# Token mixing of a recurrent stage moved to GpSimd, with one matmul for each mixed projection

## The diff under test

GpSimd makes the difference of each token to the one before, scales it by the mixing columns and adds the token, for keys, values and the second receptance; each of the three projections is then one matmul. VectorE mixes the first receptance and the hidden layer from the same differences, in place of a ScalarE pass and a VectorE pass. Numerator, denominator and quotient go from VectorE to GpSimd. The copy of the keys goes; running maximum and exponents read PSUM, and the rows have 64 elements, not 65. The norm weights are applied in `normal1` and `normal2`. The weights are loaded once, without scaling. Some waits are new, and period and places of all steps are other ones.

```diff
-    TURNS, PERIOD = NL * NT, 17.9
+    TURNS, PERIOD = NL * NT, 15.2
...
+            def difference1(m):
...
+                pool.tensor_tensor(step1[:], hp1[:, :, 0:S], hp1[:, :, 1:S1], ALU.subtract).then_inc(stepped1, 1)
+            def scale_kv(m):
...
+                pool.tensor_tensor(kv[:], step1[:].rearrange("p (o b) t -> p o (b t)", o=1).to_broadcast([P, 2, CT]),
+                                   along(told[:, l, 0:2]).to_broadcast([P, 2, CT]), ALU.mult).then_inc(kv_scaled, 1)
+            def mix_kv(m):
...
+                pool.tensor_tensor(kv4, kv4, hp1[:, :, 1:S1].rearrange("p (o b) t -> p o b t", o=1).to_broadcast([P, 2, NB, S]),
+                                   ALU.add).then_inc(kv_mixed, 1)
+            def numerator(m):
...
+                pool.tensor_tensor(flat(gv[:])[:, :, 1:S], flat(gv[:])[:, :, 1:S], num[:, :, 0:S - 1], ALU.add).then_inc(top, 1)
+            def denominator(m):
...
+                pool.tensor_tensor(flat(dn[:])[:, :, 1:S], ex[:, 0, :, 1:S], den[:, :, 0:S - 1], ALU.add).then_inc(low, 1)
+            def quotient(m):
...
+                pool.tensor_tensor(gv[:], gv[:], tokens(dl[:]), ALU.mult).then_inc(wkv, 1)
+            def difference2(m):
...
+                pool.tensor_tensor(step2[:], hp2[:, :, 0:S], hp2[:, :, 1:S1], ALU.subtract).then_inc(stepped2, 1)
+            def scale_r2(m):
...
+                pool.tensor_tensor(flat(rmix2[:]), step2[:], cold[:, l, 1:2].rearrange("p (j o) -> p j o", o=1)
+                                   .to_broadcast([P, NB, S]), ALU.mult).then_inc(r2_scaled, 1)
+            def mix_r2(m):
...
+                pool.tensor_tensor(flat(rmix2[:]), flat(rmix2[:]), hp2[:, :, 1:S1], ALU.add).then_inc(r2_mixed, 1)
+            staggered(TURNS, PERIOD, (13.3, difference1), (17.7, scale_kv), (18.2, mix_kv), (35.1, numerator),
+                      (33.1, denominator), (36.4, quotient), (50.9, difference2), (56.3, scale_r2), (56.4, mix_r2))
...
-                pe.matmul(ps[:, bank, :], now[:, 3 * l + j, :], hp1[:, :, 1:S1], start=True, stop=False)
-                return pe.matmul(ps[:, bank, :], old[:, 3 * l + j, :], hp1[:, :, 0:S], start=False, stop=True)
...
+                pe.matmul(ps[:, 2, :], wkvr[:, 3 * at(m)[0], :], kv[:, 0, :], start=True, stop=True).then_inc(k_mm, 1)
...
+                pe.matmul(ps[:, 3, :], wkvr[:, 3 * at(m)[0] + 1, :], kv[:, 1, :], start=True, stop=True).then_inc(v_mm, 1)
...
-                pe.matmul(ps[:, 7, :], rnow[:, l, :], hp2[:, :, 1:S1], start=True, stop=False)
-                pe.matmul(ps[:, 7, :], rold[:, l, :], hp2[:, :, 0:S], start=False, stop=True).then_inc(rr_mm, 1)
+                pe.matmul(ps[:, 7, :], wr2[:, l, :], rmix2[:], start=True, stop=True).then_inc(rr_mm, 1)
...
-                act.activation(flat(rmix[:]), hp1[:, :, 1:S1], ACT.Identity, scale=tnow[:, l, 2:3]).then_inc(half_rmix, 1)
-                act.activation(kk[:, :, 1:S1], flat(ps[:, 2, :]), ACT.Copy).then_inc(kc, 1)
-                act.activation(flat(mix[:]), hp2[:, :, 1:S1], ACT.Identity, scale=cnow[:, l, 0:1]).then_inc(half_mix, 1)
...
+                dve.scalar_tensor_tensor(hp1[:, :, 1:S1], flat(xw[:, c]), col[:, l, 0:1], flat(rsa[:]), ALU.mult, ALU.mult) \
+                    .then_inc(h1, 1)
...
+                dve.scalar_tensor_tensor(flat(rmix[:]), step1[:], told[:, l, 2:3], hp1[:, :, 1:S1], ALU.mult, ALU.add) \
+                    .then_inc(rmixed, 1)
...
+                dve.tensor_tensor_scan(tokens(mm[:]), tokens(decay[:, at(m)[0], :, :]), ps[:, 2, :], LOW, ALU.add, ALU.max) \
...
+                dve.scalar_tensor_tensor(ex[:, 1, :, 1:S], mm[:, :, 0:S - 1], rate[:, l:l + 1], mm[:, :, 1:S], ALU.add, ALU.subtract)
+                dve.tensor_tensor(ex[:, 2, :, 1:S], flat(ps[:, 2, :])[:, :, 1:S], mm[:, :, 1:S], ALU.subtract).then_inc(ab_arg, 1)
...
+                dve.tensor_tensor_scan(tokens(den[:]), tokens(ex[:, 1, :, :]), tokens(ex[:, 2, :, :]), 0.0, ALU.mult, ALU.add) \
...
+                dve.tensor_tensor_scan(tokens(num[:]), tokens(ex[:, 1, :, :]), tokens(bv[:]), 0.0, ALU.mult, ALU.add) \
...
-                dve.tensor_tensor(flat(gv[:]), flat(gv[:]), num[:, :, 0:S], ALU.add).then_inc(top, 1)
-                dve.tensor_tensor(flat(dn[:]), ex[:, 0, :, 1:S1], den[:, :, 0:S], ALU.add).then_inc(low, 1)
-                dve.tensor_tensor(gv[:], gv[:], dn[:], ALU.mult).then_inc(wkv, 1)
...
+                dve.scalar_tensor_tensor(flat(mix[:]), step2[:], cold[:, l, 0:1], hp2[:, :, 1:S1], ALU.mult, ALU.add) \
```

More of the change, by code:

```diff
@@ L1650, in rwkv @@
-        rate, decay = s.sb("rate", [P, NL]), s.sb("decay", [P, NL, NB, S1])
+        told, cold = s.sb("told", [P, NL, 3]), s.sb("cold", [P, NL, 2])
+        rate, decay = s.sb("rate", [P, NL]), s.sb("decay", [P, NL, NB, S])
         wo_mean, lnf, endw = s.sb("wo_mean", [P, NL]), s.sb("lnf", [P, 1]), s.sb("endw", [P, P])
         sqa, rsa, sqb, rsb = (s.sb(x, [P, CT]) for x in ("sqa", "rsa", "sqb", "rsb"))
-        hp1, hp2, kk, mm, bv, num, den = (s.sb(x, [P, NB, S1]) for x in ("hp1", "hp2", "kk", "mm", "bv", "num", "den"))
@@ L1654, in rwkv @@
-        ex = s.sb("ex", [P, 3, NB, S1])
-        gv, dn, er, er2, mix, rmix = (s.sb(x, [P, CT]) for x in ("gv", "dn", "er", "er2", "mix", "rmix"))
+        hp1, hp2 = s.sb("hp1", [P, NB, S1]), s.sb("hp2", [P, NB, S1])
+        mm, num, den, dl = (s.sb(x, [P, NB, S]) for x in ("mm", "num", "den", "dl"))
+        ex, bv = s.sb("ex", [P, 3, NB, S]), s.sb("bv", [P, NB, S])
+        gv, dn, er, er2, mix, rmix, rmix2 = (s.sb(x, [P, CT]) for x in ("gv", "dn", "er", "er2", "mix", "rmix", "rmix2"))
+        step1, step2, kv = s.sb("step1", [P, NB, S]), s.sb("step2", [P, NB, S]), s.sb("kv", [P, 2, CT])
@@ L1656, in rwkv @@
         rl = s.sb("rl", [P, FT, CT])
         ps = s.psum("ps")[0]
[L1658 to L1661, removed]
+        col_loaded, wo_loaded, w_loaded, w_steps, rate_exp, ready, c_mm, entered = (s.sem(x) for x in (
+            "col_loaded", "wo_loaded", "w_loaded", "w_steps", "rate_exp", "ready", "c_mm", "entered"))
@@ L1662, in rwkv @@
+        sq1, var1_mm, ln1, rs1, h1, k_mm, v_mm, r_mm, rc, er_exp, er_ready, mx = (s.sem(x) for x in (
+            "sq1", "var1_mm", "ln1", "rs1", "h1", "k_mm", "v_mm", "r_mm", "rc", "er_exp", "er_ready", "mx"))
         ab_arg, ab_ready, g_raw, g_arg, g_ready, bv_ready, den_ready, num_ready, gv_ready, top, low, low_r = (
@@ L1664, in rwkv @@
                                "gv_ready", "top", "low", "low_r"))
-        ln_low, rec, wkv, o_mm, xc2, sq2, var2_mm, ln2, rs2, h2, half_mix, mixed = (s.sem(x) for x in (
-            "ln_low", "rec", "wkv", "o_mm", "xc2", "sq2", "var2_mm", "ln2", "rs2", "h2", "half_mix", "mixed"))
-        half_rmix, rmixed = s.sem("half_rmix"), s.sem("rmixed")
+        ln_low, rec, wkv, o_mm, xc2, sq2, var2_mm, ln2, rs2, h2, mixed = (s.sem(x) for x in (
+            "ln_low", "rec", "wkv", "o_mm", "xc2", "sq2", "var2_mm", "ln2", "rs2", "h2", "mixed"))
+        stepped1, kv_scaled, kv_mixed, rmixed, stepped2, r2_scaled, r2_mixed = (s.sem(x) for x in (
+            "stepped1", "kv_scaled", "kv_mixed", "rmixed", "stepped2", "r2_scaled", "r2_mixed"))
         kka_mm, kkb_mm, rr_mm, relu, sr, vv_mm, rrc, er2_exp, er2_ln, er2_ready, z, z_mm, xc3 = (s.sem(x) for x in (
@@ L1674, in rwkv @@
         xres, center, avg, eps = k["x"], k["center"], k["avg"], k["eps5"]
-        LOADS = 18
+        LOADS = 2 * NL + 2
         def at(m):
@@ L1682, in flat, with tokens @@
             return t.rearrange("p (b t) -> p b t", t=S)
+        def tokens(t):
+            return t.rearrange("p b t -> p (b t)")
         esq, ehs = [rl[:, 0, :], rl[:, 1, :]], [rl[:, 2, :], rl[:, 3, :]]
@@ L1689, in _ @@
             wkvro, cols = d["L2_attn_wkvro"], d["L2_attn_col"]
[L1690 to L1696, removed]
+            sp.dma_start(col[:], cols.rearrange("l p j -> p l j")).then_inc(col_loaded, 16)
+            sp.dma_start(lnf[:], d["L2_attn_lnf"]).then_inc(col_loaded, 16)
+            sp.dma_start(wo[:], wkvro[:, :, 3, :].rearrange("l p o -> p l o")).then_inc(wo_loaded, 16)
+            for l in range(NL):
+                sp.dma_start(wkvr[:, 3 * l:3 * l + 3, :], wkvro[l, :, 0:3, :]).then_inc(w_loaded, 16)
+            sp.dma_start(wr2[:], wkvro[:, :, 4, :].rearrange("l p o -> p l o")).then_inc(w_loaded, 16)
             sp.dma_start(wck[:], d["L2_attn_wck"].rearrange("l p f -> p l f")).then_inc(w_loaded, 16)
@@ L1699, in _, with along @@
                 sp.dma_start(wcv[:, l, :, :], d["L2_attn_wcv"][l].rearrange("(a p) o -> p a o", p=P)).then_inc(w_loaded, 16)
+        @block.gpsimd
+        def _(pool):
+            pool.wait_ge(ready, 1)
+            def along(part):
+                return part.rearrange("p (j o) -> p j o", o=1)
+            def difference1(m):
+                pool.wait_ge(h1, m + 1)
+                if m:
+                    pool.wait_ge(kv_scaled, m)
+                    pool.wait_ge(rmixed, m)
```

(181 more changed lines are left out.)

33 lines of the change are left out of this document (4 added, 29 removed).

## The computation

```python
for l in range(4):
    h = layer_norm(x, ln1_w[l])
    prev = time_shift(h)                 # the token before; zero ahead of the first
    k = (h * tm_mix_k[l] + prev * (1 - tm_mix_k[l])) @ tm_k_w[l].T
    v = (h * tm_mix_v[l] + prev * (1 - tm_mix_v[l])) @ tm_v_w[l].T
    r = sigmoid((h * tm_mix_r[l] + prev * (1 - tm_mix_r[l])) @ tm_r_w[l].T)
    x = x + (r * wkv_scan(k, v, time_decay[l], time_first[l])) @ tm_o_w[l].T
    h = layer_norm(x, ln2_w[l])
    prev = time_shift(h)
    kk = (h * cm_mix_k[l] + prev * (1 - cm_mix_k[l])) @ cm_k_w[l].T
    vv = square(relu(kk)) @ cm_v_w[l].T
    rr = sigmoid((h * cm_mix_r[l] + prev * (1 - cm_mix_r[l])) @ cm_r_w[l].T)
    x = x + rr * vv
x = layernorm(x_in + layer_norm(x, lnf_w))
```

## Where the time went without the edit

| | |
|---|---|
| median of 3 runs | 5414.7 us (5412.59 to 5421.2) |
| profiled execution | 5419.36 us, span 5417.5 us |
| busy, whole span | PE 4650.8, ACT 3207.2, DVE 3531.0, POOL 1242.0 us |
| 2400 to 2600 us, inside the stage | PE 200.00, DVE 186.20, ACT 177.77, POOL 0.00 us; granted clock 1.00 |
| one 128x512 MATMUL record of the stage | 592 ns |

### Profiler output for the unedited kernel

How to read it: one execution, slowest core, us unless ns; L and a number is a source line. 1 busy time by engine, 2 the same in 40 slices (tenths; PEclk the granted TensorE clock), 3 DMA queues, 4 the chain that set the end, 5 groups by cost and what they waited for, 6 DMA issues and landing times. The chain is left out here.

```text
span 5417.5 us, 103282 instructions
## 1 busy us (share of the span) xinstructions
PE 4650.8 (86%) x39189; PEld 2986.3 (55%) x39189; DVE 3531.0 (65%) x5370; ACT 3207.2 (59%) x5889; POOL 1242.0 (23%) x940
## 2 busy tenths in 40 slices
PE   6989978889968886999999996657778989999887
PEld 4667646556656664344444432445555656777664
DVE  5867767557763334999999973353226986666647
ACT  5867767466663333888888874352226874444356
POOL 1112134111106660000000000116551111222327
PEclk9999989899989998999999998779998999999999
DMA  2000000000021113000000000121112000000110
GB/s 75 2 4 2 2 5 1 4 11 2 2 68 43 43 42 99 1 0 1 1 1 0 1 0 13 47 68 42 41 45 63 2 14 1 2 2 1 50 50 32
DMA packets 121972, 119.55 MB, mean 22 GB/s; under 512 B 19104, under 2 KB 104096, under 8 KB 119712
## 3 DMA queue, kind: packets, MB, share of 16 engines
q1 hardware_dynamic: 104096, 77.38, 4.6%
q0 software_dynamic: 17408, 35.69, 2.4%
HBM read 82.60 MB, written 30.41 MB: 21 GB/s over the span
## 5 line engine op out<-in xcount | busy, mean ns | idle before, releaser
L1352 PE MATMUL L_ffn_ps<-L_ffn_down,L_ffn_mT 128*128 x1904 | 281.0, 289 | 168.8 <-ACT L_ffn_mT L1435 85.9
L1352 PEld LDWEIGHTS L_ffn_ps<-L_ffn_down,L_ffn_mT 128*128 128x128 f32 x1904 | 246.1, 196 | 319.6 <-issue 309.8
L1292 POOL DMA_INDIRECT L_ffn_xg<-L_ffn_xrows,L_ffn_take x272 | 264.5, 972 | 332.4 <-DVE L_ffn_take L1576 249.7
L2185 POOL COPY L_xattn_c<-main_ctx 128x512 f32 x16 | 9.8, 611 | 1410.5 <-DVEq L2251 1274.5
L1298 POOL DMA_INDIRECT L_ffn_yrows<-L_ffn_yo,L_ffn_put x272 | 266.3, 979 | 268.9 <-DVE L_ffn_yo L1600 114.6
L1435 ACT ACTIVATE L_ffn_mT<-L_ffn_ps 128x512 f32<-128x512 f32 x136 | 81.2, 597 | 330.2 <-remote 174.0
L1334 PE MATMUL L_ffn_ps<-L_ffn_up,L_ffn_xT 128*128 x544 | 258.6, 558 | 4.1 <-issue 3.6
L1754 PE MATMUL L_attn_ps<-L_attn_mix,L_attn_wck 128*128 128x512 f32 x512 | 240.7, 592 | 1.9 <-ACT L_attn_rl L1895 1.9
L1770 PE MATMUL L_attn_ps<-L_attn_rl,L_attn_wcv 128*128 128x512 f32 x512 | 240.9, 593 | 0.5 <-ACT L_attn_rl L1899 0.5
L268 POOL TENSOR_TENSOR L_attn_Kbd<-L_attn_Kt,main_head_of_row 128x1024 f32<-128x1024 f32 x64 | 121.3, 1895 | 498.8 <-ACT L_attn_Kt L406 498.8
L268 POOL TENSOR_TENSOR L_xattn_Kbd<-L_xattn_Kt,main_head_of_row 128x1024 f32<-128x1024 f32 x64 | 126.4, 1975 | 471.7 <-ACT L_xattn_Kt L406 471.7
(11 more groups left out here) (619 smaller groups left out, 13486.5 us busy)
## 6 DMA issues: line engine op xcount, KB each, us to landing
L_ffn_row_hot<-L_ffn_yrows SPq DMA_DIRECT2D x32, 256.0 KB, 2.9
L_ffn_col_hot<-L_ffn_yrows SPq DMA_DIRECT2D x32, 256.0 KB, 3.4
L_ffn_w<-in_L_ffn_e_W SPq DMA_DIRECT2D x32, 256.0 KB, 4.8
L_ffn_xrows<-L_ffn_xtok SPq DMA_DIRECT2D x42, 192.0 KB, 2.4
L_ffn_xg<-L_ffn_xrows,L_ffn_take POOLq DMA_INDIRECT x272
L_ffn_yrows<-L_ffn_yo,L_ffn_put POOLq DMA_INDIRECT x272
main_x<-in_xT SPq DMA_DIRECT2D x4, 1024.0 KB, 11.0
main_ctx<-in_ctxT SPq DMA_DIRECT2D x4, 1024.0 KB, 13.0
```

Of the source, the lines that this page charges most:

```text
L1292: pool.indirect_dma_start(xg[t % RING][:], None, xrows, bass.IndirectOffsetOnAxis(ap=take[:, t:t + 1], axis=0)) \
L1352: g = pe.matmul(ps[1][:, 3, 0:P], mT[u][0:rows[a], a * P:(a + 1) * P], down[0:rows[a], bass.ds(at + a * P, P)], start=(a == 0), stop=(a == ...
```

## Measured

Run time went up by 1.1%.

| | before | after |
|---|---|---|
| median | 5413.57 us (6 runs) | 5474.22 us (6 runs) |
| range | 5411.02 to 5421.20 | 5465.93 to 5482.48 |
| ratio | | 1.0110, 95% interval 1.0097 to 1.0123 |
| profiled execution | 5419.36 us, span 5417.5 | 5487.65 us, span 5485.8 |
| busy, PE / DVE / ACT / POOL | 4650.8 / 3531.0 / 3207.2 / 1242.0 | 4585.0 / 3662.0 / 3110.8 / 2126.5 |

A forecast was written before the change was run, and what follows sets the result against it. TensorE bounded the old 16.3 us turn; now GpSimd's 12.9 us, VectorE's 5.5 and 1.2 of waiting add to 19.6. Over 64 turns that costs about 210 us, less 10 at the start: 5610 us, range 5460 to 5710.

The forecast's parts named there:

- the exclusion: In each turn, VectorE instructions with two SBUF inputs and GpSimd instructions exclude each other, so their times add to 18.4 us.
- TensorE bounds the stage: TensorE is busy for all of 200 us; three of 19 matmuls fewer make its turn 13.7 us, from 16.3.
- the size of the turn: One turn of the stage was to take 19.6 us in place of 16.3, costing about 210 us over 64 turns.
- The way of the sum: Per turn, 12.9 us of GpSimd, 5.5 of VectorE and 1.2 of both waiting for data were added to 19.6 us.
- The term that was most off: Some 1.2 us a turn in which both GpSimd and VectorE wait for data, an estimate.
- GpSimd's work: Nine new GpSimd instructions a turn were to take 12.9 us.
- VectorE's term: Eight VectorE instructions a turn with two SBUF inputs: six at 0.55 us and two scans at double, 5.5 us.
- The rival: Exclusion seldom bites, GpSimd's 12.9 us hides beside TensorE, turns take about 14.2 us: 5275 us; chance of faster 0.22.
- The start: The shorter start before the stage's turns was to give back some 10 us.

## Looking back

### Why the prediction named the right cause and the wrong size

The forecast was slower, 5610 us, 195 us over the time before; measured were 61 us. The time lay in the range of 5460 to 5710 us, 14 us from its lower end, but the change is less than a third of the forecast.

**The main cause of the slowdown: the exclusion, as forecast.** In these runs a VectorE instruction with two SBUF inputs and a GpSimd instruction that reads SBUF shut each other out, and the change put nine of the latter into every turn, beside eight of the former. With all nine replaced by fills of about the same total time, and the same signals, order and waits on other engines, the kernel took 5299.82 us, 0.980 of the kernel before, where the changed one takes 1.011 of it. The exclusion thus costs the changed kernel some 170 us (174 by the medians, 166 by the two ratios) and turns a gain of 109 us into a loss of 61. The converse holds as well: additions on GpSimd that nobody waits for made the old kernel 227 us slower, and fills with the same busy time of GpSimd, 133 us of 200, only 18 us. The Trainium skill, "SBUF — State Buffer", section "Who interferes with whom", says that such a VectorE instruction contends with a GpSimd instruction that reads SBUF and not with one that only writes it; these two runs agree, at 227 and 18 us.

**TensorE bounds the stage, and the change takes three of 19 matmuls from it: right, and no longer what counted.** TensorE fell from 200.00 to 169.40 us busy of 200. VectorE became the busy engine, at 197.58 us, but a good part of that is standing. Against its own unblocked rows (means of 2300 to 3000 us), one turn's scan of the numerator lost 1.89 us (3.11 against 1.22), the hidden layer's mix 0.78, the first norm 0.36, an exponent 0.32, the clamp 0.28, the second norm 0.19 and a sum 0.08: 3.9 us. All but the clamp have two SBUF inputs; the clamp took as long beside fills, 0.70 us, so its 0.28 us is not of this cause. Dropped instructions gave VectorE only some 2 us. The turn went from 16.19 to 17.20 us.

**The step that failed: the size of the turn.** The forecast added 12.9 us of GpSimd, 5.5 us of VectorE's two-input instructions, and 1.2 us in which neither works, to 19.6 us. Measured were 17.2. The way of the sum held: over 2300 to 3000 us of the timelines, a GpSimd instruction or one of the eight VectorE instructions was in progress for 98.8% of the time. The term that was most off is the last: 0.2 us of a turn had neither, where 1.2 us had been put in with no row behind it. That is 1.0 of the 2.4 us. Another 0.8 is GpSimd's work: its nine instructions take 12.1 us at their shortest, since the two differences and the smaller scaling take 1.04 us, the addition over 1024 elements 2.16 us and the last mix 1.17 us, where 1.27, 0.95, 2.49 and 1.27 had been put in. The remaining 0.6 us would be VectorE's term, 4.9 us in place of 5.5. It fits the edges of neighbours that overlap: the numerator, for one, began on GpSimd inside a VectorE sum of 0.66 us and lost 0.30 us only. That last split is arithmetic, not a test. The turn was put 14% too long, but the stage pays only what goes beyond the old 16.2 us, 1.0 us and not 3.3, so the cost came out three times too large.

**The sum itself was no exact model.** When the slowest scan took one input from PSUM, it fell from 3.11 to 1.22 us as the exclusion says, but the kernel took 5456.26 us, 18 us less than the changed kernel by the medians and 9 us by the ratios, not the 69 to 119 us expected. Ahead of the very next instruction, the sum with the receptance, VectorE then idled 1.0 us a turn for ScalarE's logarithm, and the sum stood behind GpSimd's numerator for another 1.0 us. A second wait was hidden under the first. Which loop through GpSimd, TensorE and ScalarE holds that logarithm back was read from a timeline only in part and is left open.

**The rival, a turn of 14.2 us and 5275 us if the exclusion seldom bites: well sized, with the wrong condition.** With GpSimd's work replaced by fills the turn was 14.6 us and the time 5299.82 us. But in the changed kernel the exclusion bites in nearly every turn: the numerator's scan took 3.1 us in 63 of 64. (The rival's own terms, with the 10 us of the start, give 5271 us and not 5275.)

**The start** came 9.4 us earlier, against 10 forecast.

### What to carry to other kernels

Work moved to an idle GpSimd isn't free for VectorE when GpSimd's instructions read SBUF and VectorE's have two SBUF inputs: look in the old trace for one VectorE product of two SBUF tiles that overlaps a GpSimd instruction, and price the whole plan with it. Here that found the cause and the sign, but added up to three times the cost. VectorE instructions with one of two inputs in PSUM ran beside GpSimd unhindered here (a scan took 1.22 us beside an addition of 2.17 us), so an offload belongs beside those. Where the price is the small difference of two large sums, every term needs a row behind it. Take a lengthened instruction for a wait before taking it for work: here 3.9 of 17 us of VectorE's "busy" time a turn was standing, and removing the longest of these waits uncovered the next.

### Unexpected behaviour of the hardware

- A clamp with one SBUF input and an SBUF output grew from 0.418 to 0.734 us beside fills, which have no input, while instructions with two SBUF inputs did not grow. The Trainium skill, "SBUF — State Buffer", section "Who interferes with whom", has VectorE's instructions in a two-port mode contend with GpSimd; the 0.418 us for 512 elements, against 0.685 us for a product of two tiles, would fit such a mode; no run tests it.
- GpSimd's time for 512 elements depended on its inputs: 1.27 us for a product of two tiles, 1.04 us for the difference of a tile to itself shifted by one token, and 1.04 us for a scaling by a broadcast column.
- Reading the keys from PSUM cost the running maximum nothing: 1.207 us over 512 elements, against 1.235 us over 520 with the keys in SBUF.
